# A fixed order of expert slots, score tiles and chain products on PE, with a matching order on ScalarE, in a TTT layer with a gated mixture of experts

**Trace summary.** One profiled execution on the slowest core, in us unless ns is written; L12 is line 12 of the kernel. 1 busy time (PEld: TensorE's weight loads), 2 busy tenths in 40 slices (PEclk: granted clock), 3 DMA queues, 4 the chain that ended last, 5 costly groups with the idle time before them and its releaser, 6 DMA issues.

```text
span 277.6 us, 5087 instructions
## 1 busy us (share of the span) xinstructions
PE 209.6 (75%) x1754; PEld 155.4 (56%) x1754; DVE 211.3 (76%) x546; ACT 138.2 (50%) x296; POOL 127.8 (46%) x173
## 2 busy tenths in 40 slices
PE   8318991069977995899299955995999799939663
PEld 6205561043656773778167643684777577828452
DVE  2999999996029499969948994959499998895312
ACT  2411663052492575187146707570567586873840
POOL 2356298066663294266226611663284373151034
PEclk9856998556999799799959997599699999986899
DMA  6992000300000300020030002000300160000011
GB/s 187 406 322 76 3 0 0 81 0 1 2 2 6 77 2 0 9 75 2 0 81 2 0 7 77 0 2 5 79 1 2 18 201 19 1 0 0 4 76 77
DMA packets 21706, 13.22 MB, mean 48 GB/s; under 512 B 10417, under 2 KB 20017, under 8 KB 21169
## 3 DMA queue, kind: packets, MB, share of 16 engines
q1 hardware_dynamic: 21168, 12.03, 14.3%
q10 hardware_dynamic: 512, 0.87, 1.0%
HBM read 11.02 MB, written 1.84 MB: 46 GB/s over the span
## 4 chain that ended last, share of the span: by engine, by line
DVE 39%; PE 34%; ACT 14%; issue 7%; POOL 2%; DMA 2%; DVEq 0%; POOLq 0%; SPq 0%; ACTq 0%
PE bank L1055 10%; DVE dW L815 5%; DVE pr L810 5%; PE bank L976 5%; PE bank L1023 4%; DVE pr L749 4%; DVE bank L760 3%; ACT L504 3%; PE bank L1129 3%; PE bank L1075 3%; ACT upw L491 2%; DVE mif L714 2%; DMA small<-in_small 2%; ACT xqm L535 2%; PE bank L1103 2%
## 5 line engine op out<-in xcount | busy, mean ns | idle before, releaser
L1023 PE MATMUL bank<-xqm,xkT 32*32 32x128 f32 x512 | 22.8, 298 | 35.5 <-ACT A L474 20.0
L320 POOL TENSOR_TENSOR hh<-gate,upw 128x256 f32<-128x256 f32 x32 | 24.2, 759 | 49.4 <-ACT upw L491 49.3
L265 POOL TENSOR_TENSOR A<-A,mask 128x256 f32<-128x256 f32 x32 | 23.4, 734 | 47.7 <-ACT A L474 47.5
L1023 PEld LDWEIGHTS bank<-xqm,xkT 32*32 32x32 f32 x512 | 13.1, 113 | 45.2 <-ACT A L474 21.6
L474 ACT ACTIVATE A<-bank,one 128x256 f32<-128x256 f32 x32 | 15.1, 473 | 46.1 <-PE bank L1023 46.0
L1075 PE MATMUL bank<-down,hT 128*128 128x256 f32 x128 | 36.6, 414 | 0.0
L784 DVE RECIPROCAL bank<-sv 128x32 f32<-128x32 f32 x16 | 5.7, 358 | 35.6 <-ACT sv L480 35.2
L1055 PE MATMUL bank<-gup_hi,xn_hi 128*128 128x512 f32 x64 | 32.5, 508 | 0.0
L1055 PE MATMUL bank<-gup_hi,xn_lo 128*128 128x512 f32 x64 | 28.1, 438 | 0.0
L1055 PE MATMUL bank<-gup_lo,xn_hi 128*128 128x512 f32 x64 | 27.9, 437 | 0.0
L1075 PEld LDWEIGHTS bank<-down,hT 128*128 128x128 f32 x128 | 24.6, 214 | 2.3
(11 more groups left out here) (149 smaller groups left out, 485.4 us busy)
## 6 DMA issues: line engine op xcount, KB each, us to landing
wblk<-w_blocks SPq DMA_DIRECT2D x8, 512.0 KB, 4.0
sgpad<-in_gup SPq DMA_DIRECT2D x1, 1024.0 KB, 9.7
G<-in_gup SPq DMA_DIRECT2D x1, 1024.0 KB, 11.7
down<-in_down SPq DMA_DIRECT2D x1, 1024.0 KB, 14.3
xkT<-in_x_bt SPq DMA_DIRECT2D x1, 1024.0 KB, 4.7
out<-G SPq DMA_DIRECT2D x4, 256.0 KB, 2.5
wkv<-in_wkv ACTq DMA_DIRECT2D x1, 512.0 KB, 4.1
x_bt<-in_x_bt SPq DMA_DIRECT2D x1, 512.0 KB, 7.6
```

What stands on the lines that cost most here:

```text
L320: pool.tensor_tensor(hh[:, i % 2, :, :], gate[:, i % 2, :, :], upw[:, i % 2, :, :], ALU.mult).then_inc(S_["h"], 1)
L1023: ins = pe.matmul(bk[32 * b:32 * b + 32, P * hf:P * hf + P], xkT[32 * q:32 * q + 32, hf, j, GT * b:GT * b + GT], xqm[32 * q:32 * q + 32, j ...
```

**Starting point.**

| | before |
|---|---|
| median of 3 runs (lowest to highest) | 278.29 us (276.3 to 278.8) |
| the profiled execution, its time | 279.46 us |
| the profiled execution, first to last instruction | 277.6 us |
| busy: PE / PE weight loads | 209.6 us (75%) / 155.4 us (56%) |
| busy: DVE / ACT / POOL | 211.3 us (76%) / 138.2 us (50%) / 127.8 us (46%) |
| mean granted TensorE clock | 0.865 |
| chain that ended last, by engine | DVE 39%, PE 34%, ACT 14%, issue 7%, POOL 2%, DMA 2% |

**Computes.**

```
# s: test-time training, 32 heads of 8 channels, a scan over 16 minibatches of 16 tokens
def step(carry, x):
    W1_s, b1_s = carry
    xq, xk, xv, eta_mb = x
    Z1 = xk @ W1_s + b1_s
    grad = _ln_fused_l2_bwd(Z1, xv - xk, ln_w, ln_b)
    Attn1 = jnp.tril(xq @ xk.swapaxes(-1, -2))
    b1_bar = b1_s - jnp.tril(eta_mb) @ grad
    Z1_bar = xq @ W1_s - eta_mb * Attn1 @ grad + b1_bar
    last_eta = eta_mb[:, :, -1, :, None]
    W1_new = W1_s - (last_eta * xk).swapaxes(-1, -2) @ grad
    b1_new = b1_s - jnp.sum(last_eta * grad, axis=-2, keepdims=True)
    out = xq + _ln(Z1_bar, ln_w, ln_b)
# then s = _ln(out) @ o_w.T
# g = silu(FFN): 8 experts, the best 2 of each token by softmax of hs @ router_gate.T,
# h = up * silu(gate), h @ expert_down[e], weighted and summed
```

**Patch.** Six parts. (1) The routing indices `mif` (16 numbers a partition) are cast into PSUM (bank 3) instead of SBUF. (2) `lower_half` is one POOL instruction of 2048 columns, not four of 512. (3) In group 1, `upper_half(2)` moves from after `route_weights` in the second fill to the first fill, behind the transposes. (4) PE's order: all of the second query channels and rows ahead of the first score tile; in each phase a slot, tile 1, `group_end(j - 1)`, tile 2, slot, tile 3, slot, tile 4, `group_start(j)` (of the phase's own group, one phase earlier than before), the next pair rows, the other slots. (5) The slots of the phases are 3, 5, 5, 5, 5, 5, 4, which is all 32, so none is in the tail. (6) ACT and POOL follow that order. ACT's second square root of a group has a fixed place behind the copy of tile 4, and in group 1 it comes ahead of the second slot; `half_out(0)` moves from phase 5 to 4.

```diff
...
 NS = NF * NE // 2
-FIRST_HALF = [0, 2, 2, 3, 3, 3, 3, 3]
-SLOTS = [0, 4, 4, 4, 4, 4, 4, 4]
+SLOTS = [0, 3, 5, 5, 5, 5, 5, 4]
...
         mi = sb("mi", [P, NF, 8], U32)
-        mif = sb("mif", [P, NF, 2])
+        mif = bank[3][:, 488:488 + 2 * NF].rearrange("p (f k) -> p f k", k=2)
         gap = sb("gap", [P, NF])
...
                 pool.wait_ge(S_["hi"], n + 1)
-                for c in range(0, 2048, 512):
-                    pool.tensor_tensor(lo[:, c:c + 512].bitcast(F32R), full[:, c:c + 512], hi[:, c:c + 512],
-                                       ALU.subtract).then_inc(S_["split"], 1)
+                pool.tensor_tensor(lo.bitcast(F32R), full, hi, ALU.subtract).then_inc(S_["split"], 1)
...
             lower_half(1)
-            pool.wait_ge(S_["mask"], 1)
-            mask_scores(0, 1)
             lower_half(2)
             masked_queries(1)
-            for i in range(2, 5):
+            pool.wait_ge(S_["mask"], 1)
+            for i in range(1, 5):
                 mask_scores(0, i)
...
             for j in range(1, NG):
-                if j == 6:
-                    half_scale(0)
+                slots = list(range(slot, slot + SLOTS[j]))
+                slot += SLOTS[j]
+                if j == 1:
+                    hidden_product(slots.pop(0))
+                    pad_grads(0)
+                else:
+                    pad_grads(j - 1)
+                    hidden_product(slots.pop(0))
+                mask_scores(j, 1)
                 if j > 1:
-                    mask_scores(j, 1)
-                    hidden_product(slot)
                     mask_scores(j, 2)
-                    pad_grads(j - 1)
-                    mask_scores(j, 3)
-                    hidden_product(slot + 1)
+                    hidden_product(slots.pop(0))
                 else:
-                    mask_scores(1, 1)
-                    pad_grads(0)
-                    mask_scores(1, 2)
-                    mask_scores(1, 3)
-                    hidden_product(slot)
+                    hidden_product(slots.pop(0))
+                    mask_scores(j, 2)
+                mask_scores(j, 3)
+                hidden_product(slots.pop(0))
                 mask_scores(j, 4)
...
                     bias_targets(j + 1)
-                for i in range(slot + 1 if j == 1 else slot + 2, slot + SLOTS[j]):
+                if 1 < j < 6:
+                    query_bias(2 * (j - 2))
+                if j == 5:
+                    half_scale(0)
+                for i in slots:
                     hidden_product(i)
-                if j < 5:
-                    query_bias(2 * (j - 1))
-                slot += SLOTS[j]
             pad_grads(NG - 1)
-            for i in range(slot, NS):
-                hidden_product(i)
-                if i == slot:
-                    half_scale(1)
+            half_scale(1)
             pool.wait_ge(S_["xt"], 16)
...
             preload_sqrt(1)
+            high_half(2)
+            queries_out(1)
+            step_std(2)
+            query_rows(0)
+            query_rows(1)
             act.wait_ge(S_["hi"], 2)
-            scores_out(0, 1)
-            step_std(2)
-            high_half(2)
-            scores_out(0, 2)
-            scores_out(0, 3)
-            query_rows(0)
-            scores_out(0, 4)
-            queries_out(1)
-            query_rows(1)
-            scores_out(1, 1)
+            for i in range(1, 5):
+                scores_out(0, i)
+            act.wait_ge(S_["wx"], 1)
             slot = 0
             for j in range(1, NG):
+                slots = list(range(slot, slot + SLOTS[j]))
+                slot += SLOTS[j]
+                expert_slot(slots.pop(0))
+                if j == 1:
+                    preload_sqrt(3)
+                    scores_out(1, 1)
+                    step_std(3)
+                    expert_slot(slots.pop(0))
+                    scores_out(1, 2)
+                else:
+                    preload_sqrt(2 * j)
+                    scores_out(j, 1)
+                    step_std(2 * j)
+                    scores_out(j, 2)
+                    if j == 4:
+                        half_out(0)
+                    expert_slot(slots.pop(0))
+                scores_out(j, 3)
+                expert_slot(slots.pop(0))
+                scores_out(j, 4)
                 if j > 1:
-                    step_std(2 * j)
-                if j == 5:
-                    half_out(0)
-                scores_out(j, 2)
-                scores_out(j, 3)
-                if j == 1:
-                    act.wait_ge(S_["wx"], 1)
-                    expert_slot(0)
-                else:
-                    expert_slot(slot + 1)
-                scores_out(j, 4)
-                for i in range(slot + 1 if j == 1 else slot + 2, slot + FIRST_HALF[j]):
+                    preload_sqrt(2 * j + 1)
+                    step_std(2 * j + 1)
+                for i in slots:
                     expert_slot(i)
-                preload_sqrt(2 * j)
-                step_std(2 * j + 1)
-                for i in range(slot + FIRST_HALF[j], slot + SLOTS[j]):
-                    expert_slot(i)
-                slot += SLOTS[j]
-                if j + 1 < NG:
-                    scores_out(j + 1, 1)
-                    expert_slot(slot)
-                    preload_sqrt(2 * j + 1)
             act.wait_ge(S_["small2"], 16)
+            expert_slot(NS)
+            expert_slot(NS + 1)
             norm_z(0)
-            expert_slot(slot)
             half_out(1)
...
             norm_z(1)
-            for i in range(slot + 1, NS):
-                expert_slot(i)
-            post_rows(0)
-            expert_slot(NS)
-            post_rows(1)
+            for f in range(4):
+                post_rows(f)
             norm_o(1)
-            post_rows(2)
-            post_rows(3)
-            expert_slot(NS + 1)
             for f in range(4, NF):
...
                 link(ins, S_["rdve"], r0)
-                link(v.tensor_copy(mif[:, :, :], mi[:, :, 0:2]), S_["rdve"], r0)
+                link(v.tensor_copy(mif, mi[:, :, 0:2]), S_["rdve"], r0)
...
-            def group(j, ring, late=None, last=False):
+            def group(j, ring, early=None, late=None, last=False):
...
                         group_to_pairs(1 - ring, bank[5 if first else 2]).then_inc(S_["pair_done"], 1)
+                    if early and i == 0:
+                        early()
                     if late and i == 1:
...
-            def routes_and_inputs():
-                route_weights()
-                upper_half(2)
-            group(1, 1, routes_and_inputs)
+            group(1, 1, lambda: upper_half(2), route_weights)
             with v.Fori(0, 4, 2) as i:
...
                         pe.wait_ge(S_["pair_done"], 2)
-                        pe.wait_ge(S_["split"], 12)
+                        pe.wait_ge(S_["split"], 3)
                         pe.wait_ge(S_["hi"], 3)
...
             channels(wk, (0, 1), 1, "kch")
-            tile(0, 1)
-            tile(0, 2)
-            tile(0, 3)
-            query_rows(0)
-            tile(0, 4)
             pe.wait_ge(S_["kchc"], 4)
             channels(wq, (0, 1), 1, "qch")
+            query_rows(0)
             query_rows(1)
+            tile(0, 1)
+            group_start(0)
+            for i in range(2, 5):
+                tile(0, i)
             slot = 0
             for j in range(1, NG):
-                last = slot + SLOTS[j]
+                slots = list(range(slot, slot + SLOTS[j]))
+                slot += SLOTS[j]
+                expert_slot(slots.pop(0))
                 tile(j, 1)
                 if j == 1:
-                    group_start(0)
-                    tile(j, 2)
-                    tile(j, 3)
-                    expert_slot(slot)
-                    tile(j, 4)
-                    expert_slot(slot + 1)
-                    tile(j + 1, 0)
-                else:
-                    expert_slot(slot)
-                    tile(j, 2)
-                    if j != 5:
-                        group_start(j - 1)
-                    tile(j, 3)
-                    expert_slot(slot + 1)
-                    tile(j, 4)
-                for i in range(slot + 2, last):
-                    expert_slot(i)
-                    if i == slot + 2 and 1 < j < NG - 2:
-                        tile(j + 1, 0)
-                if j == 5:
-                    group_start(4)
+                    expert_slot(slots.pop(0))
                 if j == 4:
...
                 group_end(j - 1)
-                slot = last
-            group_start(NG - 1)
+                tile(j, 2)
+                if j > 1:
+                    expert_slot(slots.pop(0))
+                tile(j, 3)
+                expert_slot(slots.pop(0))
+                tile(j, 4)
+                group_start(j)
+                if j + 2 < NG:
+                    tile(j + 1, 0)
+                for i in slots:
+                    expert_slot(i)
             half_bias(1)
```

(9 more changed lines are left out.)

**Estimate beforehand.** Waits between engines were taken to bound the kernel, PE and DVE being about three quarters busy. Start -12.1, groups -3.7 and tail -8.9 sum to -24.7; 278.3 - 24.7 = 253.6, said as 254 us, range 242 to 265.

**Outcome.** Change in run time: -9.4%.

| | before | after |
|---|---|---|
| median | 278.55 us (276.3 to 281.4, 4 runs) | 251.22 us (250.95 to 253.53, 4 runs) |
| ratio after / before | | 0.906, 95% interval 0.899 to 0.913 |
| first to last instruction, profiled execution | 277.6 us | 251.7 us |
| busy PE / DVE | 75% / 76% | 82% / 85% |
| mean granted TensorE clock | 0.865 | 0.885 |

254 us was forecast, and the range held the time. The parts of the sum did not come as forecast: the start gave half of what was expected, the groups more than three times as much. A ratio is formed from the executions within 1.5% of a kernel's fastest and a median from all of them, so the two can differ by up to 1%.

The account below looks back on a forecast made before the run.

Parts of the forecast that it names:

- the start: Up to group 2's start on DVE: 75.1 instead of 87.29 us, from ACT's order alone, -12.1 us.
- the groups: Groups 2 to 6: 125.5 us against 129.2, with DVE setting the period and POOL holding L779, -3.7 us.
- the tail: Behind the groups: no wait at L887, earlier second projection, later norm_z(0), -8.9 us in all.
- rival 1: L779 slips in at POOL's next instruction boundary: groups 2 to 6 take 116 us, about 245 in all; chance 0.22.
- a cast into PSUM takes 0.2 us beside a busy POOL: Cast L714 before group 1: from 5.25 to about 0.2 us, -5.05 us.
- Group 1 starts at 44.6: Group 1's start on DVE: 47.81 - 3.25 us, from the shorter cast (-5.05) and the later upper_half(1) (+1.8).
- the delay of `upper_half(1)`: At the start, L832 must wait for POOL's one long low half and ends at 39.9 us: +1.8 us.
- I let L779 wait for the end of a run of POOL: L779 waits for POOL's whole run, not one instruction: to 56.8 us in group 1; decides 3.7 us or more.
- The second square root of group 1: ACT's square root for group 1's second minibatch at 67.8 us; L784 falls from 81.47 to 69.3.
- 20.6 us, under 21.8, PE at full clock: Groups: PE needs 20.6 us a phase with five slots, a group about 21.8, so DVE sets the period.
- Rival 2: PE sets the period, 1.5 to 2 us more in each of five phases: 262 to 264 us; chance 0.18.
- Group 4: Takes 25.8 us: half_bias ahead of tile 2 adds 1.9 us to the period of 24.0.

Follow-up runs that it names:

- mif_sbuf: The changed kernel with the routing indices cast into SBUF again, the rest as changed: 253.10 us, ratio 0.913 to the kernel before.
- gap_psum: The changed kernel with the second operand of the router's gap (L701) copied into PSUM first: 247.64 us, ratio 0.889 to the kernel before.
- chunks: The changed kernel with the low halves again in four POOL instructions of 512 columns: 248.60 us, ratio 0.895 to the kernel before.
- mif_psum_alone: The kernel before with only the cast into PSUM: 274.12 us beside 276.64, ratio 1.000.
- after_again: The changed kernel itself measured once more, as base beside the variants: 251.75 us, ratio 0.909 to the kernel before.
- tail_slots: The changed kernel with four slots a phase and the five left over behind phase 7: 272.29 us, ratio 0.983 to the kernel before.

**Why the prediction was right, and where it was not.**

**The sum.** Forecast: -12.1 at the start, -3.7 in the groups, -8.9 in the tail, -24.7. Measured in the profiles: group 2 starts at 80.8 instead of 87.3 (-6.5), groups -13.3, tail -6.1, together -25.9. The total came out by luck: +5.6 and +2.8 us of error at the start and in the tail, and -9.6 in the groups. With the groups of rival 1 (116 us) the sum would have been -34.2, and the first two errors alone bring that to -25.8.

**The cast and the start.** That a cast into PSUM takes 0.2 us beside a busy POOL was right, but the changed kernel does not show it, since POOL is idle at 48.56 and the cast into SBUF takes 0.17 there as well (`mif_sbuf`). `gap_psum`, `chunks` and `mif_psum_alone` show it: 0.18 us each, beside a low half. "Group 1 starts at 44.6" was wrong by 4.2 us. The step that failed is the delay of `upper_half(1)`: it was counted as +1.8 us and no more, but it moves L701 out of the time of POOL's queries into that of the next low half. The cost that the prediction put at nothing, without naming the instruction, is L701's 4.1 us. Undoing either cause (`gap_psum`, `chunks`) gives the time back. I had the rule at hand, in the same section that the prediction quotes (the Trainium skill, SBUF — State Buffer, Who interferes with whom): a DVE instruction with two SBUF inputs contends with a GpSimd instruction that reads SBUF. The trace agrees: 4.30 us with two SBUF operands, 0.2 with one of them in PSUM.

**L770.** "I let L779 wait for the end of a run of POOL" failed, and this is the wrong step that cost most in the groups. It waited for one instruction (59.21, not 61.0), and in the groups of the changed kernel it took at most 0.34 us. The runs showed both kinds for the same code (1.29 and 5.25 us for the cast), so one row of one execution could not carry the 9 us between the forecast (254) and rival 1 (245). In the nine profiles with long low halves this instruction took 3.60 to 3.80 us in group 1, to the end of POOL's instruction in work. That is the rule of the Trainium skill, SBUF — State Buffer, section Who interferes with whom: the pair of ports is locked for the instruction in work. The rule does not tell what the profile of before shows, where the cast's 5.25 us go on over four boundaries of POOL. The prediction counted three, and took POOL's run to end at 47.06; the mask product behind the low half belongs to it, and the cast ended with that one (at 47.78):

```profile
47.02 0.72 POOL L265 TENSOR_TENSOR A<-A,mask 128x256 f32<-128x256 f32 x1
```

Why the cast was held over all of these stays open. The groups of rival 1 were put at 116 us and took 115.9.

**The second square root of group 1.** ACT's order was the mechanism; the size was off. From group 1's start to L775 it was to be 24.7 us and took 26.2, since PE ran at the lower clock to the end of slot 1: copies of tiles 2 to 4 came 1.67 us apart. DVE waited 4.34 us where none was expected. This changes between executions too: in `after_again` PE had its full clock for tiles 3 and 4 (0.64 us each, the copies 1.23 us apart), L775 came 24.6 us behind the group's start, and DVE waited 2.72 us. The experiment on the kernel before adds that with the move alone and the old phases behind it, 12.4 us at the start of group 2 are 5.1 at the start of group 3.

**PE in the groups.** "20.6 us, under 21.8, PE at full clock" was right: it idles 1.4 us or less ahead of tile 1 and keeps 0.99. Rival 2 did not come. What I had not seen is that the five slots are what keeps the clock, not a burden that it must bear: with four slots the same order runs at 0.88, its groups take 8.1 us more, and the whole is 1.7% faster than the kernel before instead of 9%.

**Group 4.** Forecast 25.8, measured 25.1, by the bias as said, but only 2.0 us of it are the bias matmuls: the group's end behind them runs at the lower clock and takes 1.3 us more (3.53 and not 2.21). The two make the 3.3 us over group 3's 21.8. The wait was for ACT's square root (3.4 us), not for POOL.

**The tail.** "From L887 to the second projection 5.5 us" was right (5.6). Two terms were low. `norm_z(0)` came at s + 23.2 rather than 22.4, and the second projection ran for the most part at the lower clock (0.68 on the mean), 5.41 us for its 16 matmuls against 3.72 before. The two make 2.5 of the 2.8 us that are missing.

**What to carry to other kernels.**

Idle time of an engine that is not the bottleneck can still cost something, if that engine's clock falls with it: move work from a serial tail into the short idle gaps of PE and check the granted clock of the stretch, not only the busy share. When an instruction is moved by two microseconds, look at what the instructions behind it will now meet. Here a tiny operation with two SBUF operands waited for all that was left of a long GpSimd instruction (4.30 us); one operand in PSUM (0.17 us) or shorter GpSimd pieces (0.41 us) avoided this. A very long duration of a tiny instruction in a single profile should be taken as a draw, and both its values carried to the sum.

**What the runs showed of the hardware.**

- The same instruction beside the same POOL work can be held for one piece or for a whole run: the cast of 16 numbers took 5.25 us in one profile and 1.29 in another; with its output in PSUM it took 0.18 us in the three profiles named above, beside a low half.
- How long PE was idle does not tell by itself when the clock falls. After 2.96 us without work in phase 4 of `tail_slots` the next tile took 1.08 us instead of 0.64. After 3.35 us in phase 3 of the same profile it took 0.64, and the group's end behind it slowed down (3.37 us instead of 2.21). After 1.40 us in the changed kernel the tile and the bias kept the full clock and the group's end lost it (3.53 us instead of 2.21).
- One POOL instruction of 2048 columns takes 4.51 us (4.61 for the first), four of 512 take 4.92. The forecast of 4.5 us was right. Its 2.1 ns a column are the step from the pitch of 256 columns (0.70 us) to that of 512 (1.23), and not the pitch of 256 columns itself, which would give 2.7.
